# Graph network with experts: the edge filters' bias by a copy of ScalarE into PSUM instead of a product of TensorE

**Trace summary.** One profiled execution on the slowest core, in us unless ns is written; L12 is line 12 of the kernel. 1 busy time (PEld: TensorE's weight loads), 2 busy tenths in 40 slices (PEclk: granted clock), 3 DMA queues, 4 the chain that ended last, 5 costly groups with the idle time before them and its releaser, 6 DMA issues.

```text
span 917.6 us, 15343 instructions
## 1 busy us (share of the span) xinstructions
PE 774.9 (84%) x3814; PEld 408.8 (45%) x3860; DVE 679.6 (74%) x2009; ACT 421.6 (46%) x1110; POOL 519.4 (57%) x525
## 2 busy tenths in 40 slices
PE   0586559999999999999999999998965599999991
PEld 0462234444444444444444444446644466555550
DVE  7599739999999999999999999996745222222220
ACT  0459835555565555656555555554352022221220
POOL 9100077777777777777777777730000357777762
PEclk9998969999999999999999999999977599999996
DMA  9229624333333333333333333440221258988976
GB/s 198 71 89 251 219 80 118 100 99 100 110 111 110 104 99 98 98 103 114 106 111 99 98 98 98 107 95 12 68 90 57 66 143 231 219 221 223 224 171 150
DMA packets 55892, 113.70 MB, mean 124 GB/s; under 512 B 11915, under 2 KB 24415, under 8 KB 55527
## 3 DMA queue, kind: packets, MB, share of 16 engines
q0 software_dynamic: 31472, 72.02, 31.0%
q1 hardware_dynamic: 23833, 41.09, 15.6%
q10 hardware_dynamic: 552, 0.17, 0.1%
HBM read 87.36 MB, written 23.82 MB: 121 GB/s over the span
## 4 chain that ended last, share of the span: by engine, by line
DVE 40%; PE 31%; issue 15%; DVEq 4%; ACT 3%; DMA 2%; SPq 2%; POOL 2%; ACTq 0%; POOLq 0%
PE ps L1470 9%; PE ps L1455 8%; DVE work L994 6%; DVE shared L1002 6%; DVE region L1027 5%; DVE work L1006 5%; DVE work L1000 5%; ACT shared L715 3%; PE ps L1311 2%; DVE shared L1013 2%; PE ps L1297 2%; DVE shared L997 2%; PE ps L1442 2%; DVE onehot L1036 1%; DMA region<-in_edge_attr_dram 1%
## 5 line engine op out<-in xcount | busy, mean ns | idle before, releaser
L1311 PE MATMUL ps<-shared,onehot 128*64 128x256 f32 x1480 | 200.5, 391 | 18.4 <-ACT shared L749 8.7
L1297 PE MATMUL ps<-wf,work 128*128 128x512 f32 x370 | 205.2, 637 | 10.4 <-DVE work L980 7.2
L749 ACT ACTIVATE shared<-shared,work 128x128 f32<-128x128 f32 x555 | 176.7, 390 | 75.7 <-DVE shared L997 75.7
L567 POOL DMA_INDIRECT shared<-node_tab,work x185 | 177.6, 960 | 57.2 <-issue 51.5
L557 POOL DMA_INDIRECT work<-edge_tab,idx x144 | 147.1, 1022 | 55.1 <-issue 30.8
L1311 PEld LDWEIGHTS ps<-shared,onehot 128*64 128x64 f32 x1480 | 93.9, 136 | 155.1 <-issue 131.1
L1027 DVE TENSOR_TENSOR region<-region,ps 128x512 f32 x185 | 124.3, 672 | 0.8 <-DVE region L1027 0.4
L603 POOL DMA_INDIRECT shared<-y_tab,eidx x48 | 48.0, 1001 | 130.7 <-DVE eidx L1166 112.8
L1002 DVE TENSOR_TENSOR shared<-ps,shared 128x384 f32<-128x384 f32 x185 | 100.6, 544 | 0.0
L616 POOL DMA_INDIRECT sum_tab<-shared,sidx x48 | 77.5, 1615 | 40.4 <-DMA sum_tab<-shared,sidx 18.2
L557 POOL DMA_INDIRECT work<-edge_tab,idx_all x41 | 41.6, 1016 | 98.8 <-DVE idx_all L969 86.6
(11 more groups left out here) (232 smaller groups left out, 1131.2 us busy)
## 6 DMA issues: line engine op xcount, KB each, us to landing
we<-in_L_ffn_w_dram SPq DMA_DIRECT2D x32, 512.0 KB, 5.4
region<-zero SPq DMA_DIRECT2D x1, 5120.0 KB, 31.9
shared<-node_tab,work POOLq DMA_INDIRECT x185
out_dram<-sum_tab SPq DMA_DIRECT2D x1, 2500.0 KB, 9.9
edge_tab<-shared SPq DMA_DIRECT2D x1, 2380.0 KB
work<-edge_tab,idx POOLq DMA_INDIRECT x144, 2.5
x<-in_x_dram SPq DMA_DIRECT2D x1, 2240.0 KB
node_tab<-tab_sb SPq DMA_DIRECT2D x10, 224.0 KB
```

What stands on the lines that cost most here:

```text
L567: nc.gpsimd.indirect_dma_start(xg[:, slot, :, :].rearrange("p a c -> p (a c)"), None, node_tab, bass.IndirectOffsetOnAxis(ap=rec_u[:, m4, ...
L749: ins = nc.scalar.activation(msg[:, t, 5 + i, :], msg[:, t, 8, :], ACT.Copy, scale=rec[:, m4, t, R_U + i:R_U + i + 1])
L1297: mm(ps[:, t % 2, :], h[:, b, 128 * t:128 * t + 128], wf2[:].rearrange("p g c -> p (g c)"), start=True, stop=False)
L1311: ins = mm(ps[COLS * half:COLS * half + COLS, 2 + t, 256 * part:256 * part + 256], lanes, msg[:, t, 4 * half + 2 * part:4 * half + 2 * par ...
```

**Starting point.**

| what | value |
|---|---|
| time, median of 3 | 919.41 us (918.88 to 920.0) |
| profiled execution: time, span | 919.37 us, 917.6 us |
| busy share of the span: PE, DVE, ACT, POOL | 84%, 74%, 46%, 57% |
| edge loop: L980 (`make_h`, once a half) x47, first and last start | 124.6 and 621.1 us |
| products of h and the filter weights, L1297 | x370, 637 ns each, two to a tile |
| product for the bias, L1299 | 0.38 us, one to a tile |
| loop's granted TensorE clock, 160 to 400 us | 1.00 of full speed |

**Computes.**

```python
h = shifted_softplus(f_ij @ Wf1 + bf1)
W = (h @ Wf2 + bf2) * rcut_ij[:, None]
m_s = s2 * W[:, :2 * F]
m_v = (v2.reshape(e, 2 * F, 3) * W[:, 2 * F:4 * F, None]).reshape(e, 6 * F)
...
agg = jax.ops.segment_sum(x_ij, idx_i, num_segments=n)
```

**Modification.** At the start TensorE makes the bias of all 128 rows once, and ScalarE keeps it in SBUF (`bias`, 128x512). In the loop ScalarE copies it into the tile's PSUM bank (`seed`), for the first two tiles excepted, and the filter product adds to what is in the bank. The wait for VectorE's last read of the bank moves from the filter product to the seed; the filter product waits for the seed.

```diff
@@ -141,6 +141,7 @@
         group = sb("group", [12, 4])
         step_diff = sb("step_diff", [128, 128])
         bf2_split = sb("bf2_split", [128, 4, C], BF16)
+        bias = sb("bias", [128, 4 * C])
         w1_raw = sb("w1_raw", [C, 2, 2, C])
         w1 = sb("w1", [C, 2, 2, C])
         w2_raw = sb("w2_raw", [C, 2, C])
@@ -722,6 +727,11 @@
             nc.scalar.copy(idx_f[:], ps[:, 1, 0:2 * WIDE]).then_inc(s_steps, 1)
 
 
+            def seed(q, t):
+
+                wait_if(act, s_msgv, HALF * q + t - 1)
+                nc.scalar.copy(ps[:, t % 2, :], bias[:]).then_inc(s_seed, 1)
+
             def copy_features(q):
 
                 act.wait_ge(s_recT, q + 1)
@@ -752,6 +762,10 @@
 
             act.wait_ge(s_winf, 48)
             act.preload_act_table_set("natural_log_exp_and_others")
+            act.wait_ge(s_biasmm, 1)
+            nc.scalar.copy(bias[:], ps[:, 2, :]).then_inc(s_bias, 1)
+            act.wait_ge(s_bias, 1)
+            act.wait_ge(s_buckets, 1)
             copy_features(0)
             softplus_exp(0)
             softplus_ln(0)
@@ -759,13 +773,18 @@
 
             def step(q, m4, n4, n2):
                 scaled(q, m4, 0)
+                seed(q, 2)
                 scaled(q, m4, 1)
                 softplus_exp(q + 1)
+                seed(q, 3)
                 softplus_ln(q + 1)
                 scaled(q, m4, 2)
+                seed(q + 1, 0)
                 if not beyond(q + 2):
                     copy_features(q + 2)
                 scaled(q, m4, 3)
+                if not is_last(q + 1):
+                    seed(q + 1, 1)
             halves(act, step)
             scaled(HALVES, HALVES % 4, 0)
             chain[0] = 2 * (HALVES + 1)
@@ -970,7 +989,8 @@
                                    ALU.mult, ALU.add).then_inc(s_idx, 1)
 
             dve.wait_ge(s_bucket, 1)
-            link(v.tensor_scalar(tile_bucket[:], ps[0:1, 0, 128:128 + SLOTCOLS], float(NB - 1), None, ALU.min))
+            v.tensor_scalar(tile_bucket[:], ps[0:1, 0, 128:128 + SLOTCOLS], float(NB - 1), None, ALU.min).then_inc(s_buckets, 1)
+            dve.wait_ge(s_buckets, 1)
 
 
             def make_h(q, b):
@@ -1293,11 +1313,15 @@
                 if t == 0:
                     pe.wait_ge(s_h, q + 1)
 
-                wait_if(pe, s_msgv, HALF * q + t - 1)
+                if isinstance(q, int) and HALF * q + t < 2:
+                    mm(ps[:, t % 2, :], h[:, b, 128 * t:128 * t + 128], wf2[:].rearrange("p g c -> p (g c)"),
+                       start=True, stop=False)
+                    mm(ps[:, t % 2, :], ones3[:], bf2_split[:].rearrange("p g c -> p (g c)"),
+                       start=False, stop=True).then_inc(s_w, 1)
+                    return
+                pe.wait_ge(s_seed, HALF * q + t - 1)
                 mm(ps[:, t % 2, :], h[:, b, 128 * t:128 * t + 128], wf2[:].rearrange("p g c -> p (g c)"),
-                   start=True, stop=False)
-                mm(ps[:, t % 2, :], ones3[:], bf2_split[:].rearrange("p g c -> p (g c)"),
-                   start=False, stop=True).then_inc(s_w, 1)
+                   start=False, stop=True, skip_group_check=True).then_inc(s_w, 1)
 
             def sum_edges(q, m4, t):
                 T = HALF * q + t
@@ -1316,6 +1340,7 @@
 
             pe.wait_ge(s_tabsb, NC)
             pe.wait_ge(s_wprep, 1)
+            mm(ps[:, 2, :], ones3[:], bf2_split[:].rearrange("p g c -> p (g c)"), start=True, stop=True).then_inc(s_biasmm, 1)
             pe.wait_ge(s_wf1in, 64)
             records(0, 0, 0)
             hidden(0)
```

More of the change, by code:

```diff
@@ L301, in build @@
         s_hmm = sem("s_hmm")
+        s_biasmm = sem("s_biasmm")
+        s_bias = sem("s_bias")
+        s_seed = sem("s_seed")
+        s_buckets = sem("s_buckets")
         s_hread = sem("s_hread")
```

**Forecast.** The prediction took a chain of waits through ScalarE and TensorE, about 12.4 us a half against VectorE's 10.75, as the bound: about 1.6 us over 46 halves, +74 us less a microsecond or two, gives 992 us, range 966 to 1020.

**After the run.** New time over old: 1.1123, so slower.

| | before | after |
|---|---|---|
| time, median of 4 | 919.14 us | 1024.22 us |
| profiled execution: time, span | 919.37, 917.6 us | 1024.28, 1022.5 us |
| edge loop, first to last start of `make_h` | 124.6 to 621.1 us | 122.4 to 725.4 us |
| one half, mean of 46 | 10.79 us | 13.11 us |
| TensorE's granted clock, 160 to 400 us | 1.00 | 0.89 |

The ratio is 1.1123, interval 1.1097 to 1.1149: slower by 105 us. The loop alone grew from 496.5 to 603.0 us, by 106.5 us, so nothing worth naming happened elsewhere.

The account below looks back on a forecast made before the run.

Parts of the forecast that it names:

- the direction: Whole kernel: predicted slower, chance 0.88, against 0.05 for faster and 0.07 for within 0.2%.
- the closed round: Edge loop, once a half: a chain of waits through ScalarE and TensorE, about 12.4 us against VectorE's 10.75.
- VectorE sets the pace before, and the bias product that goes brings nothing.: Edge loop: VectorE busy 239.84 of 240 us, 10.75 us a half; dropping TensorE's 0.38 us bias product brings almost nothing.
- ScalarE has room for the copies, its order is the trouble.: Edge loop: ScalarE, busy 137.29 of 240 us, fits four copies a half; seeds stand either side of its records wait.
- A round through both engines, with a seed on either side of the features' copy, becomes the limit.: Edge loop: the listed steps add to 12.8 us, about 12.4 after overlaps and handovers, so VectorE idles about 1.6 a half.
- the 0.67 of a softplus pass: ScalarE in the edge loop: each 128x512 seed copy priced like the softplus pass L736, 0.67 us.
- That 0.25: Edge loop: handing over from ScalarE to TensorE costs about 0.25 us, counted twice a half.
- the leg over the last softplus pass, the scaling of tile 2 and a seed: Part of the predicted edge-loop chain: softplus pass 0.67, scaled 2 0.98, seed 0.67 us, then a filter.
- The clock stays at 1.00; a lower one stands above the range.: TensorE in the edge loop: granted clock was 1.00; a lower one, once TensorE idles more, lies above 1020 us, unpriced.
- The sum: +74 us, 992 us, range 966 to 1020.: Whole kernel: 1.6 us a half over 46 halves is +74 us, less a microsecond or two at the loop's ends.
- The chain term: Edge loop: VectorE idling about 1.6 us a half over 46 halves, +74 us.
- the clock term: Edge loop: a lower granted clock once TensorE idles more, named as above the range and given no size.

**Why the direction and the closed round were right, and the time was not.**

**The cause.** The kernel became 105 us slower (919.14 to 1024.22 us) because one of the four seeds of a half stands late in ScalarE's order. ScalarE writes the bias of the next half's tile 1 only after it has waited for TensorE's transpose of the records, copied the features and scaled tile 3's messages; TensorE, which runs in order too, waits for this seed 1.72 us, and everything behind it in its order waits along: the sum of tile 3, the next hidden layer, and with that the next softplus. A closed round through TensorE and ScalarE came to 11.78 us at full clock, against VectorE's 10.79 us a half, which had been the limit. With only this seed moved ahead of the features' copy and that scaling, the kernel took 920.87 us, against 921.77 for the kernel before, timed beside it: the longer round and the clock that fell in it were both gone.

**The larger part of the loss: the clock.** In 37 of 44 rounds TensorE's granted clock was down from 2.4 to 1.2 GHz for a few microseconds around the end of the wait of 1.72 us or behind it, and the products behind the wait (1.98 in place of 1.08 us for a sum, 1.73 in place of 1.16 for the hidden layer) lie on the closed round. That lengthened the round to between 13.2 and 13.5 us, and the mean half to 13.11. With products that nobody reads put into the waits, the clock stayed at 1.00, and the kernel took 968.34 us: of 106.5 us that the loop had grown by, 59.2 belong to the clock and 47.3 to the chain of waits. The Trainium skill's page "TensorE: Matmul & The Clock Gate", section "A second HAM failure mode: psum-queue depth-cycling", describes a loop in which short idle times between groups of products make the clock move between its two levels; this trace agrees, with a granted clock of 0.63 just behind the wait and 1.00 in between.

Step by step:

- *VectorE sets the pace before, and the bias product that goes brings nothing.* Right. With the seed moved ahead, TensorE was busy 214.82 of 240 us in place of 227.71, and the time was that of before.
- *ScalarE has room for the copies, its order is the trouble.* Right: with the copies written to a tile that nobody reads, ScalarE was busy 180.60 us of 240 and the kernel took 923.72 us, the ratio to before 1.000; and one move in its order brought all of the loss back (920.87 us).
- *A round through both engines, with a seed on either side of the features' copy, becomes the limit.* Right in kind. The forecast put its length at 12.4 us and it was 11.78 at full clock. A seed takes 0.58 us and not the 0.67 of a softplus pass, and from its end to the start of the product it is 0.06 us (403.26 to 403.32), not 0.25. That 0.25 was read where TensorE waited for three scalings. Also, the leg over the last softplus pass, the scaling of tile 2 and a seed wasn't the longest: that seed ended at 410.76, and TensorE came out of the sum of tile 1 to the next filter product at 410.98. The chain went over the seed between the softplus passes and the filters of tile 3 instead.
- *The clock stays at 1.00; a lower one stands above the range.* This step failed. It was named and not priced, although the forecast itself made the half about 1.6 us longer with less work for TensorE, and so gave TensorE that much more idle time. The clock was 0.89 over 160 to 400 us. Halves at the lower clock took 1.58 us more; priced at about 1.3 us a half on average (13.11 less 11.78), it is the larger part of the loss.
- *The sum: +74 us, 992 us, range 966 to 1020.* The chain term was too large (+74 in place of +47 us) and the clock term was missing (+59 us). The two errors partly cancel, and it is by luck that 1024.22 us lies only just above the range: the chain of waits alone, with the clock kept at 1.00, gave 968.34 us, near its lower end.

**What to carry to other kernels.**

When work moves from one in-order engine to another, look at what stands ahead of it in the new order and not only at the free time: follow the wait it ends, the engine that waits, and back to the first engine; if the round closes within one iteration, its length is the iteration. Then try the place in the order before the idea is given up: here one move of one copy gave all of the loss back. And where a forecast gives TensorE new idle time inside a loop, price the products behind the wait at the lower clock too, as a case of its own with a chance.

**What the runs showed of the hardware.**

- Adding work made a kernel faster: three products a half (128, 512 and 128 columns) whose results nobody reads brought the loop from 603.0 to 543.8 us, because the granted clock went from 0.89 to 1.00. In rounds with TensorE waits of 1.72 and about 0.5 us the clock fell in 37 of 44, and in seven it didn't. Where 0.64 us was left of the longer wait, and where the seed was moved and the longest wait for a seed was 1.1 us, the stretch of 160 to 400 us had a clock of 1.00. Which of the two waits the fall hangs on, and why seven rounds were spared, these runs leave open.
- ScalarE's copy of 128x512 fp32 from SBUF took 584 ns into PSUM and 607 ns into SBUF. The Trainium skill's page "ScalarE: Activation LUTs", section "Step-by-step: what each stage is for", calls PSUM the faster destination for ScalarE; these runs agree, by 23 ns.
